# Attention's entry reordered, and the first transfers of a four-block graph network asked for later

## The edit

At the start, ScalarE no longer waits for the edges and no longer issues the two transfers of the features first; it issues them when it comes to the fifth pair of diagonals (which waits until TensorE has used two pieces). GpSimd issues the loads of the root, the gates, the bias and the node scale only once the edges' fields are turned.

In attention's entry, the first row of scores is spread in pieces, those of the first 1,000 nodes ahead of the last tile's score product. The copy of the scores' columns moves from VectorE to ScalarE, and the two small products from it move behind the first ten `tile_top`. ScalarE's work on steps 0 and 1 of the loop moves ahead of the copies of the last two tiles of the heads' features.

```diff
--- before.py
+++ after.py
@@ -648,6 +648,7 @@
                     pool.wait_ge(x_stored[q % 2], 16 * ((q - 2) // 2 + 1))
                 pool.dma_start(xin[0:P, q % 2], src).then_inc(x_in[q % 2], 16)
 
+            pool.wait_ge(fields_turned, 1)
             load_layer(RGCN0)
             with nc.allow_non_contiguous_dma(reason="one scale per node"):
                 pool.dma_start(node_scale[0:P, :], a["node_vec"].rearrange("(t p) -> p t", p=P)).then_inc(node_in, 16)
@@ -1038,6 +1039,20 @@
 
                 node_scores(NT - 2)
                 transpose_tile(GAT, NT - 1)
+
+                def spread_piece(h, first, last):
+
+                    for at in range(first, last, 512):
+                        bank, col = divmod(at, 512)
+                        end = min(at + 512, last, (bank + 1) * 512)
+                        mm = pe.matmul(ps[:, 5 * (1 - h % 2) + bank, col:col + end - at], lhsT=ident[0:8, h:h + 1].broadcast_to([8, 128]),
+                                       rhs=score_rows[:, at:end], start=True, stop=True)
+                    return mm
+
+                pe.wait_ge(agg_out, agg_before(GAT))
+                pe.wait_ge(score_row, 1)
+                spread_piece(0, 0, 512)
+                spread_piece(0, 512, 8 * P)
                 node_scores(NT - 1)
 
                 def spread_scores(h):
@@ -1068,10 +1083,10 @@
                     pe.transpose(ps[0:2 * NT, top_bank(h), 256:256 + P], score2[0:P, h].rearrange("p v t -> p (v t)"),
                                  ident[0:P, 0:P]).then_inc(top_transposed, 1)
 
-                pe.wait_ge(agg_out, agg_before(GAT))
                 pe.wait_ge(hT_ready, NT * (GAT + 1))
                 pe.wait_ge(score_row, 2)
-                spread_scores(0)
+                spread_piece(0, 8 * P, 1024)
+                spread_piece(0, 1024, NODES).then_inc(adrow_mm, 1)
                 for t in range(NT):
                     last = pe.transpose(ps[0:P, 3, 8 * t:8 * t + 8], score_rows[:, t * P:(t + 1) * P], ident[0:8, 0:8])
                 last.then_inc(columns_ready, 1)
@@ -1115,10 +1130,7 @@
 
         @block.scalar
         def _(act):
-            act.wait_ge(edge_in, 64)
             x_rows = a["x"].rearrange("(t p) f -> p t f", p=P)
-            act.dma_start(first_x[0:MOST_ROWS], x_rows[0:MOST_ROWS]).then_inc(first_x_in, 16)
-            act.dma_start(first_x[MOST_ROWS:P], x_rows[MOST_ROWS:P]).then_inc(first_x_in, 16)
             act.wait_ge(const_ready, 7)
             act.wait_ge(att_in, 32)
             for b in range(2):
@@ -1161,6 +1173,9 @@
             for d in range(BASES):
                 if d >= 4:
                     act.wait_ge(basis_used, 2 * (d - 3))
+                if d == 4:
+                    act.dma_start(first_x[0:MOST_ROWS], x_rows[0:MOST_ROWS]).then_inc(first_x_in, 16)
+                    act.dma_start(first_x[MOST_ROWS:P], x_rows[MOST_ROWS:P]).then_inc(first_x_in, 16)
                 if d == 5:
                     gather_fields()
                 if d == 18:
@@ -1322,16 +1337,8 @@
                     act.activation(head_rows[0][v][:, 0:8 * P].rearrange("p (n c) -> p n c", n=2), ps[:, b0:b0 + 2, 0:4 * P], ACT.Copy)
                     act.activation(head_rows[0][v][:, 8 * P:NODES], ps[:, b0 + 2, 0:2 * P], ACT.Copy).then_inc(headrow_ready, 1)
 
-            copy_ad_row(1)
-            for t in range(NT):
-                high_part(GAT, t)
-                if t == 1:
-                    copy_ad_row(2)
-                if t == 3:
-                    copy_head_rows()
-                if t == 5:
-                    copy_ad_row(3)
-
+            act.wait_ge(columns_ready, 1)
+            act.activation(score[0:P].rearrange("p t v -> p (t v)"), ps[0:P, 3, 0:8 * NT], ACT.Copy).then_inc(score_copied, 1)
             def copy_top_rows(h):
 
                 act.wait_ge(top_transposed, h)
@@ -1352,13 +1359,32 @@
                 if t == 0:
                     last.then_inc(head_scaled, 1)
 
-            copy_top_rows(1)
-            for i in range(HEADS * NT):
+            def weigh(i):
+
                 h, k = divmod(i, NT)
                 act.wait_ge(below, i + 1)
                 act.activation(pos_t[0:P, i % 3], pos_t[0:P, i % 3], ACT.Relu, bias=minus_slope_dst[0:P, k, h:h + 1]).then_inc(above_zero, 1)
                 act.wait_ge(above_zero, i + 1)
                 act.activation(pos_t[0:P, i % 3], pos_t[0:P, i % 3], ACT.Exp, scale=-1.0).then_inc(expd, 1)
+
+            copy_ad_row(1)
+            for t in range(NT):
+                if t >= NT - 2:
+                    weigh(t - NT + 2)
+                high_part(GAT, t)
+                if t == 1:
+                    copy_ad_row(2)
+                if t == 3:
+                    copy_head_rows()
+                if t == 5:
+                    copy_ad_row(3)
+
+            for i in range(HEADS * NT):
+                h, k = divmod(i, NT)
+                if i >= 2:
+                    weigh(i)
+                if i == 0:
+                    copy_top_rows(1)
                 if k == TOP_ROWS_AT + 1 and 1 <= h < HEADS - 1:
                     copy_top_rows(h + 1)
                 if h and 2 <= k <= 6:
@@ -1761,11 +1787,6 @@
                     for t in range(NT):
                         epilogue(l, t)
 
-                dve.wait_ge(columns_ready, 1)
-                step(dve.tensor_copy(score[0:P].rearrange("p t v -> p (t v)"), ps[0:P, 3, 0:8 * NT]))
-                dve.engine_nop().then_inc(score_copied, 1)
-                dve.tensor_scalar(minus_rest_dst[0:P], score[0:P, :, 0:4], SLOPE - 1.0, None, ALU.mult)
-                dve.tensor_scalar(minus_slope_dst[0:P], score[0:P, :, 0:4], -SLOPE, None, ALU.mult)
 
                 def tile_top(h, t):
 
@@ -1806,6 +1827,9 @@
                         tile_top(h, t)
                     if h == 0:
                         dve.engine_nop().then_inc(first_tops, 1)
+                        dve.wait_ge(score_copied, 1)
+                        dve.tensor_scalar(minus_rest_dst[0:P], score[0:P, :, 0:4], SLOPE - 1.0, None, ALU.mult)
+                        dve.tensor_scalar(minus_slope_dst[0:P], score[0:P, :, 0:4], -SLOPE, None, ALU.mult)
                     finish_tops(h)
                 dve.wait_ge(x3_in, 16)
                 dve.wait_ge(adrow_ready, HEADS - 1)
```

## The program it belongs to

```python
h = jnp.maximum(_layernorm(x, axis=-1), 0.0)
x = x + _L0_gnn_ref(h, edge_index, edge_type_2, basis1, att1, gate_w1, root1, bias1, ...)
...
# first block, each of its two layers
w = jnp.einsum('rb,bio->rio', att, basis)            # 30 bases of 512 x 512, 2 relations
gate = jax.nn.sigmoid(x_j @ gate_w[r, :, 0])         # x_j = x[col]
msg = gate[:, None] * x_j @ w[r]                     # chosen by edge type
return segment_sum(msg, row) + x @ root + bias
...
# attention block, 4 heads of 128
h = jnp.einsum('hif,ni->hnf', W, x)
logits = einsum('hl,hel->he', a_src, h[:, src]) + einsum('hl,hel->he', a_dst, h[:, dst])
lw = jax.nn.leaky_relu(logits, negative_slope=0.2).T
ex = jnp.exp(lw - jax.ops.segment_max(lw, src)[src])
attn = ex / jax.ops.segment_sum(ex, src)[src]
agg = segment_sum(attn[:, :, None] * transpose(h_dst), src)
```

## Where the time went without the edit

| | before |
|---|---|
| median of 3 runs | 1567.27 us |
| the profiled execution's own time | 1562.99 us |
| its span | 1561.4 us |
| TensorE busy | 1469.1 us (94%) |
| VectorE busy | 771.9 us (49%) |
| ScalarE busy | 381.3 us (24%) |
| GpSimd busy | 303.6 us (19%) |
| DMA moved | 136.59 MB, mean 87 GB/s |
| TensorE's share of the chain that ended last | 75% |
| VectorE's share of it | 10% |
| DMA's share of it | 4% |

### One profiled run, no edit

The page is one execution under the profiler, slowest core; times in us unless marked ns, Lnnn a source line. Parts: engine busy times, 40 slices in busy tenths (PEclk is TensorE's granted clock), DMA queues, the critical chain, the costliest instruction groups (busy, mean ns, idle before and its releaser), DMA issues.

```text
span 1561.4 us, 14355 instructions
## 1 busy us (share of the span) xinstructions
PE 1469.1 (94%) x5653; PEld 869.4 (56%) x5653; DVE 771.9 (49%) x1119; ACT 381.3 (24%) x610; POOL 303.6 (19%) x308
## 2 busy tenths in 40 slices
PE   4998999999999999999999999999999999997776
PEld 2344555557854567744444444457457457645676
DVE  6433799897782123322113145222112215598997
ACT  1132333333202122210001000110110112226785
POOL 3888888800000011101000111000000011100000
PEclk9999999999999999999999999999999999798999
DMA  9988354444440032273000232810010013200021
GB/s 228 280 261 257 86 134 107 113 138 162 135 135 0 0 104 83 80 152 101 0 0 0 87 86 79 167 61 1 0 57 5 1 28 85 77 36 33 34 62 39
DMA packets 57105, 136.59 MB, mean 87 GB/s; under 512 B 17886, under 2 KB 29488, under 8 KB 56403
## 3 DMA queue, kind: packets, MB, share of 16 engines
q1 hardware_dynamic: 23964, 75.92, 16.6%
q0 software_dynamic: 18800, 47.76, 11.8%
q10 hardware_dynamic: 14270, 11.94, 2.8%
HBM read 109.33 MB, written 22.93 MB: 85 GB/s over the span
## 4 chain that ended last, share of the span: by engine, by line
PE 75%; DVE 10%; issue 5%; DMA 4%; POOL 3%; ACT 1%; ACTq 1%; SPq 0%; DVEq 0%; POOLq 0%
PE ps L815 33%; PE ps L889 11%; PE ps L896 11%; PE ps L902 9%; PE ps L789 5%; DVE arena L1854 3%; POOL edge_table L668 3%; DMA arena<-in_L_gnn_basis 2%; PE ps L809 2%; DVE arena L1456 2%; DVE max_t L1773 1%; DMA adj_count<-arena 1%; PE ps L866 1%; PE ps L766 1%; PE ps L772 1%
## 5 line engine op out<-in xcount | busy, mean ns | idle before, releaser
L815 PE MATMUL ps<-arena 128*125 128x512 f32 x1360 | 610.8, 600 | 0.0
L815 PEld LDWEIGHTS ps<-arena 128*125 128x125 f32 x1360 | 250.0, 190 | 283.9 <-issue 283.6
L668 POOL DMA_INDIRECT edge_table<-arena x160 | 221.2, 1382 | 74.0 <-issue 73.7
L889 PE MATMUL ps<-arena 125*125 125x512 f32 x400 | 172.7, 592 | 0.0
L896 PE MATMUL ps<-z_rel,wide 125*125 125x512 f32 x720 | 170.0, 396 | 1.9 <-DVE z_rel L1530 1.6
L896 PEld LDWEIGHTS ps<-z_rel,wide 125*125 125x125 f32 x720 | 132.9, 186 | 35.6 <-DVE z_rel L1530 2.4
L1456 DVE SCALAR_TENSOR_TENSOR arena<-arena,att 128x1024 f32<-128x1024 f32 x116 | 143.0, 1278 | 7.3 <-DMA arena<-in_L_gnn_basis 6.9
L902 PE MATMUL ps<-z_sage,counts 125*125 125x512 f32 x600 | 146.0, 402 | 0.0
L1105 PE MATMUL ps<-arena 125*125 125x129 f32 x800 | 105.3, 293 | 34.3 <-DVE arena L1854 33.7
L789 PE MATMUL ps<-arena 128*128 128x512 f32 x240 | 115.3, 628 | 17.3 <-DMA arena<-in_L_gnn_basis 9.7
L1192 ACT ACTIVATE arena<-ps 128x500 f32<-128x500 f32 x80 | 46.5, 582 | 342.0 <-PE ps L809 342.0
(11 more groups left out here) (204 smaller groups left out, 1369.0 us busy)
## 6 DMA issues: line engine op xcount, KB each, us to landing
arena<-in_L_gnn_basis SPq DMA_DIRECT2D x120, 512.0 KB, 5.0
x_resid<-arena POOLq DMA_DIRECT2D x30, 250.0 KB, 2.7
adj_weight<-arena ACTq DMA_DIRECT2D x50, 122.1 KB
counts<-adj_count POOLq DMA_DIRECT2D x1, 6103.5 KB, 34.7
arena<-adj_weight SPq DMA_DIRECT2D x2, 2929.7 KB
arena<-x_resid POOLq DMA_DIRECT2D x20, 250.0 KB, 3.2
arena<-in_L_gnn_W POOLq DMA_DIRECT2D x4, 1024.0 KB, 6.6
arena<-gat_rows SPq DMA_DIRECT2D x6, 625.0 KB, 4.6
```

Of the source, the lines that this page charges most:

```text
L668: pool.indirect_dma_start(table_d, bass.IndirectOffsetOnAxis(slot[:, c:c + 1], 0), rec[:, c, :], None, bounds_check=last_slot, oob_is_err= ...
L815: last = pe.matmul(bank, lhsT=hT_tile(g)[:, k, :], rhs=w(k), start=(k == 0), stop=(k == KT - 1))
L889: last = pe.matmul(bank, lhsT=adjacency[:, t, k * P:(k + 1) * P], rhs=zfull[0:P, k, :], start=(k == 0), stop=(k == NT - 1))
```

## Timing with the edit

Faster: a run takes 0.60% less time than it did.

The kernel after takes 1556.45 us by the median (1553.33 to 1558.27). Its ratio to the kernel before is 0.9940, with a 95% interval of 0.9929 to 0.9950: 9.4 us of 1567.27, by the interval 7.8 to 11.1. It is faster by over 0.3%. (The two medians lie 10.8 us apart.

The account below looks back on a forecast made before the run. VectorE was taken to pace attention and transfers to bind the start; 1567.3 less 8.5 us (attention) and 2 us (start) gave 1557 us, range 1549 to 1563, with 0.84 for faster by over 0.3%.

Parts of the forecast that it names:

- VectorE to pace attention throughout: Attention: VectorE sets the pace to the end, with its tops and then 40 loop steps.
- The waits of VectorE that the forecast named: Attention: VectorE idles 10.39 us before its first top and 5.64 us at the loop for ScalarE's first exponential.
- The loop's start, forecast 5.2 us: Loop's start: nearly all of 5.64 us idleness goes, less 0.3 us for two small products moved behind the tops.
- The entry, forecast 3.3 us: Attention's entry: first top needs only spread row and masks, last mask about 1355.8, so tops start some 3.3 us sooner.
- the spread row: Attention's entry: the row's spreading, partly ahead of the last score product, was put at 1355.5.
- The forecast that TensorE follows: Attention's entry: TensorE waited for the first tops, so it moves sooner with them; no separate size.
- The start, forecast 2 us kept: Kernel's start: TensorE begins near 9 instead of 15.00; most of the 6 us is paid back, 2 us kept.
- third step: Start, 45 to 95 us: TensorE busy 48.59 of 50 us, DMA share 0.91, so a little room keeps 2 us.
- The scatters, counted as nothing: GpSimd's scatters: can start about 5 us sooner, but TensorE and VectorE pace them later, so no gain counted.
- The way to be slower: Start: features share DMA with awaited pieces and root, combination some 10 us behind, near 1572 us; slower overall given 0.03.
- attention's sum: Attention: entry's 3.3 us and loop start's 5.2 us, together 8.5 us.

## Review

### Why the prediction came out

**The main cause.** The kernel is faster because attention's loop starts sooner: VectorE begins its first top 2.36 us sooner, and it no longer waits 5.64 us before the loop's first product, which comes 62.30 us behind the last statistics of the third block instead of 71.65. With attention's part alone the kernel took 0.9941 (0.9927 to 0.9955) of the time before, 9.2 us less; the whole change took 0.9940. ScalarE's two early steps alone gave 5.5 us, the entry's new order alone 3.9 us.

**Who sets the pace.** The forecast took VectorE to pace attention throughout. In the loop that holds. Between the first ten tops and the loop it did not: there the chain of the kernel before ran through TensorE (1374.27 to 1412.92 us) and then ScalarE, and with the entry alone it did so too. The waits of VectorE that the forecast named were real, but what shortened them was work taken off that other chain, by TensorE's earlier start at the entry and by ScalarE's steps standing behind two feature tiles' products fewer (8.77 instead of 13.94 us). In the trace of the whole change the chain from the first top to the loop is VectorE's; in the one with attention's part alone it is so from 1395.39 us.

**The loop's start, forecast 5.2 us.** The forecast was that ScalarE would have the first exponential ready before VectorE wants it, so that nearly all of 5.64 us of idleness goes. With the early steps alone VectorE waited 0.33 us and 5.5 us were gained (3.4 to 7.5); in the whole change there is no wait. Size and step hold. The table load of 1.28 us ahead of the first exponential went into the hidden stretch with it. The Trainium skill, "ScalarE: Activation LUTs", section "What ACT_TABLE_LOAD costs", gives about 1283 ns for the load and about 1380 ns of drain besides; the trace agrees with the load (1406.80 to 1408.08) and shows no drain, since the exponential starts at 1408.09; for this kernel the measured 1.28 us decides.

**The entry, forecast 3.3 us.** The forecast put the first top behind the last mask, 3.3 us sooner. It came 2.36 us sooner in the trace of the whole change and 2.0 us sooner with the entry alone. The mis-sized term is the spread row: put ready at 1355.5 on the clock of the trace before, it was ready at 1359.55 in a trace that runs 2.88 us later there, that is 1356.7. The two small pieces and the last score product (1.83 us) stood behind the large pieces (3.69 us) on a TensorE whose granted clock between 1347 and 1363 us was 0.66, so at 1.2 GHz instead of 2.4 for two thirds of that stretch. The forecast that TensorE follows was right: its wait for the first tops shrank from 2.57 to 0.29 us. In the trace of the whole change, with a clock of 0.95 between 1365 and 1405 us, two more waits of VectorE went that the sum had not named, 0.67 us for the copied head rows and 0.61 us for a feature tile; with the entry alone, at 0.87, they were 1.52 and 0.61. Timed, the entry alone gave 3.9 us (2.3 to 5.5). So the size of the gain, 3.3, came out although the first top gained only 2.0 to 2.4: at like clocks the loop's first product came about 3 us sooner (70.66 us behind the last statistics at 0.83, against 73.79 and 73.86 at 0.81 and 0.82). What made up the difference was not tried; that the sum hit it is in part luck.

**The start, forecast 2 us kept.** This is the term of the sum that failed. With the start's part alone the ratio was 1.0004 (0.9994 to 1.0014), that is 0.9 us less to 2.2 us more: of the 2 us nothing shows. The forecast reasoned in three steps. That TensorE would begin near 9 us was right (9.94). That the transfers would take most of it back was right, and too mild: the features landed at 59.36 instead of 42.76 us, the rate between 15 and 45 us fell from 236 to 211 GB/s, and TensorE was busy 44.99 us between 45 and 95 us, where four executions of the old start had 46.70 to 48.59. So its third step, that TensorE has a little room there to keep 2 us, is what failed. It also overlooked that TensorE takes its work in order: the small product behind piece 4 needs VectorE's ranking, which ended at 29.1 us in the traces of both kernels, so TensorE stood 6.69 us for it. The Trainium skill, "DMA: Bandwidth & Descriptors", section "Queues, rings and completion order", has each DMA engine go round between the queues that have work, packet by packet; the landings agree with it: from its buffer's release a piece took 11.53 and 9.79 us to land beside the other loads of the start before, 14.57 us in the kernel after, and once the features were in 5.50 us before (at 49.11) and 5.17 us after (at 61.20).

**The scatters, counted as nothing.** The forecast said that TensorE and VectorE pace GpSimd's 160 scatters later, so that an earlier start of them brings nothing. In most traced executions it was wrong. In all five traced kernels that asked for the features first, GpSimd had 3 to 14% of the chain; with attention's part alone the chain ran through it from the first scatter at 37.62 us to about 300. In the three that asked for them late it had 0%: there the places were turned sooner (the scatters some 3 us sooner, not 5), the scatters began at 34.79 to 35.36 us instead of 37.56 to 39.02, and the chain ran through the pieces, the one-hot pairs and their stores. So two chains of nearly equal length seem to lead through the first 340 us, of which the change shortens one by about 3 us and lengthens the other, and this may be why the late features do no harm. That these cancel is argued from the traces' chains, not shown; that the sum is nothing is measured.

**The way to be slower** was that the combination falls some 10 us behind, and it did so by 7.9 us in the trace of the whole change. (VectorE's third one-hot, released behind piece 36, came at 106.73 against 98.87, and at 103.95 with the start's part alone.) But traces of the old start lay between 98.87 and 103.24, and ScalarE's first widening, at about 340 us, moved by 3.1 us only. The 1572 us that the forecast gave for this case do not follow from its own terms: 10 us behind less 8.5 us gained in attention is about 1569.

So the total, forecast 1557 and measured 1556.45, holds because attention's sum was right within a microsecond (8.5 forecast, 9.2 measured). That it hits to half a microsecond although the 2 us of the start are not there is luck: the forecast gain is 10.5 us, the measured ratio gives 9.4, and only the two medians lie 10.8 apart.

### What to carry to other kernels

When one engine ends a stage, list each of its idle times in order of time, and for each look whose work the chain holds there: that work is what has to be moved. Work of a helper engine that only waits for its turn (here ScalarE's first steps behind the last two copies) can be moved ahead of them. Where a stage has two chains of nearly the same length, a shift that helps one and harms the other can be worth nothing, and one trace does not tell which is longer; look at the chain in several executions. Before counting on an engine's earlier start, follow its next waits in program order: an early start ends at the first wait for an engine that did not start earlier.

### What the runs showed that I had not expected

- The chain that ended last is not a property of the code alone: with one and the same start, GpSimd's share of it was 3%, 9%, 14% and 14% in four traced executions, which reached the first widening at 340.06, 341.51, 342.79 and 342.71 us.
- Attention's entry differs between executions, and the granted clock goes with it. With unchanged attention the loop's first product came 71.65, 71.70, 73.79 and 73.86 us behind the last statistics, at a mean clock over that stretch of 0.86, 0.86, 0.81 and 0.82; with all of attention's changes 64.88 and 62.30, at 0.82 and 0.86. The sixteen feature products of tiles 2 and 3 took 8.83 us in the first of these two and 7.13 us in the second. At 0.86 the gain is 9.4 us, at 0.82 it is 9.0, like the timed runs (9.2).
- Stores of finished adjacency pairs took long to land, and ScalarE had to wait for its buffers: the chain has a store of 13.80 us at 130.04 before, for which ScalarE stood 7.07 us, and of 10.46 and 15.49 us at 118.51 and 143.69 after, for which it stood 4.43 us and, behind the second, 6.25 us. What makes them so long was not tried.
